# A graph layer on one core: 49 fixed groups of target nodes with computed beginnings, for 52 groups of edges

## The diff under test

A group is now a fixed window of 128 target rows of y (group w: rows 128 w to 128 w + 127, 49 of them), with 2304 edges that begin at a computed place at or before its first edge; edges outside the window are masked off. The beginnings come from every tenth edge's `dst`; SyncE then loads each window's `src` and `dst` with a register as the offset. Routing starts four steps later in the loop. The windows of y are read by plain DMAs of up to seven windows. A block has 25 steps, the last of one group, with a third count buffer. The product of rank counts and block one-hots is written in bf16. The path for edges that do not fit keeps its old grouping.

```diff
-GC = 16
-NG = 52
+GC = 18
+NG = 49
...
+LATE = 4
...
-QP = NG // 2
+QP = (NG + 1) // 2
...
+def place_of(q):
+    return 2 if q == QP - 1 else q % 2
+
+def of_step(q):
+    return range(min(2, NG - 2 * q))
...
-        prod = [rt(f"prod{k}", [128, NW]) for k in range(2)]
+        prod = [rt(f"prod{k}", [128, NW], BF16) for k in range(2)]
...
-            load_windows(sp, src_i, src)
+            sp.dma_start(dst_rows[:], dst[0:128 * ER].rearrange("(p c) -> p c", c=ER)).then_inc(r_ld, 16)
             for a, b in HALVES:
                 sp.dma_start(x_sb[a:b, 0:EARLY, 0:D], x_v[a:b, 0:EARLY]).then_inc(s_in0, 16)
...
+            sp.wait_ge(r_start, 1)
+            for w in range(NG):
+                begin = sp.value_load(starts[0:1, w:w + 1], min_val=0, max_val=E - GE)
+                for t, a in ((src_i, src), (dst_i, dst)):
+                    sp.dma_start(t[:, w * GC:(w + 1) * GC], a[bass.ds(begin, GE)].rearrange("(p c) -> p c", c=GC)).then_inc(r_win[int(w >= BEGIN)], 16)
             for a, b in HALVES:
                 sp.dma_start(x_sb[a:b, EARLY:NS, 0:D], x_v[a:b, EARLY:NS]).then_inc(s_in, 16)
...
-                gp.indirect_dma_start(yy[:, g, 0:2 * D], None, y_table,
-                                      bass.IndirectOffsetOnAxis(ap=window_ix[:, g:g + 1], axis=0)).then_inc(w_in[g // WL], 16)
+                gp.dma_start(yy[:, a:whole, 0:2 * D], y_table[a * 128:whole * 128].rearrange("(w p) d -> p w d", p=128)).then_inc(w_in[k], 16)
...
-                for t in range(2):
-                    mm = pe.matmul(ps[:, par, t * 256:(t + 1) * 256], oht[:, buf, t, :], ohs[:, buf, t, :], start=True, stop=True)
+                for t in of_step(q):
+                    mm = pe.matmul(ps[:, BANK[place_of(q)], t * 256:(t + 1) * 256], oht[:, buf, t, :], ohs[:, buf, t, :], start=True, stop=True)
...
+            then(v.tensor_tensor(below[:].rearrange("p (w k b) -> p w k b", w=NG, b=2),
+                                 row_w[:].rearrange("p (a k b) -> p a k b", a=1, b=2).to_broadcast(over_w),
+                                 iota_w[:].rearrange("p (w a b) -> p w a b", a=1, b=2).to_broadcast(over_w), ALU.is_lt))
+            then(v.tensor_reduce(row_n[:], below[:].rearrange("p (w k) -> p w k", w=NG), mybir.AxisListType.X, ALU.add))
+            v.sem_inc(r_rows, 1)
+            v.wait_ge(pe_rows, 1)
+            then(v.tensor_scalar(start_f[:], ps[0:1, 4, 0:NG], float(ROW), -float(ROW), ALU.mult, ALU.add))
+            then(v.tensor_scalar(starts[:], start_f[:], 0.0, float(E - GE), ALU.max, ALU.min))
+            v.sem_inc(r_start, 1)
...
+            def prepare(w0, w1):
+                a, b = w0 * GC, w1 * GC
+                v.wait_ge(r_win[int(w0 > 0)], 32 * (w1 - w0))
+                then(v.tensor_scalar(nb_i[:, a:b], src_i[:, a:b], (NS + 1) / 2, 1.0 / NS, ALU.add, ALU.mult))
...
+                then(v.tensor_scalar(held[:, a:b], vd[:, a:b], 1.0, 128.0, ALU.max, ALU.min))
+                then(v.tensor_tensor(valid[:, a:b], held[:, a:b], vd[:, a:b], ALU.is_equal))
+                then(v.tensor_tensor(blk[:, a:b], blk[:, a:b], valid[:, a:b], ALU.mult))
...
-            run_mixed(v, [(AHEAD, NS, stats1), (1, NG, pick_rank), (AHEAD, NS, stats2),
-                          (AHEAD + 3, NS, xt_low), (0, NG, hot_block), (1, NG, sum_rank), (AHEAD + 4, NS, keys), (0, NG, count_own), (0, NG, values), (1, NG, hot_rank), (AHEAD + 4, NS, low)],
-                      AHEAD + 7, {NG + 1: windows, NG + 2: fit})
+            run_mixed(v, [(AHEAD, NS, stats1), (LATE + 1, NG, pick_rank), (AHEAD, NS, stats2),
+                          (AHEAD + 3, NS, xt_low), (LATE, NG, hot_block), (LATE + 1, NG, sum_rank), (AHEAD + 4, NS, keys), (LATE, NG, count_own), (LATE, NG, values), (LATE + 1, NG, hot_rank), (AHEAD + 4, NS, low)],
+                      AHEAD + 7, {2: first_part, 4: second_part, LATE + NG + 1: checks})
+            fit()
```

More of the change, by code:

```diff
@@ L14 @@
 E = 106250
-GC = 16
-NG = 52
+GC = 18
+NG = 49
 GE = 128 * GC
 EC = NG * GC
+FC = 16
+FG = 52
+FE = 128 * FC
+EF = FG * FC
+ROW = 10
+ER = E // 128
+NR = ER // ROW
+NR2 = NR + 1
+BEGIN = 10
+LATE = 4
 NI = NS // 2
 NW = NI * GC
-QP = NG // 2
+QP = (NG + 1) // 2
 RING = 8
@@ L25 @@
 NE, H = 32, 64
-LAST = (NG - 1) * GC
-TWICE = NG * GE - E
 YW = 2 * D + 2
 W1_AT = -(-NE * (D + 1) // YW)
-FREE = 25
+FIRST = 14080
+FREE = FIRST // YW
 PG = 80
@@ L37 @@
 XB = 8
-WL = 5
-BEHIND = 2736
+WL = 7
+BEHIND = 4288
 AHEAD = 1
@@ L134, in gps_layer @@
         mhalf = sb("mhalf", [128, 1])
-        pcol = sb("pcol", [128, 1])
         nobody = sb("nobody", [128, XR])
-        twice = sb("twice", [128, GC])
         iota_b = sb("iota_b", [128, 256], BF16)
-        window_ix = sb("window_ix", [128, NG], U32)
+        starts = sb("starts", [1, NG], I32)
         fits = sb("fits", [1, 1], I32)
@@ L156, in gps_layer @@
         base_f = rt("base_f", [128, NG])
-        win_f = rt("win_f", [128, NG])
+        valid = rt("valid", [128, EC], BF16)
+        row_n = rt("row_n", [128, NG])
+        start_f = rt("start_f", [1, NG])
+        iota_w = rt("iota_w", [128, 2 * NG], BF16)
+        row_w = rt("row_w", [128, NR2], BF16)
         iota_i = rt("iota_i", [128, NW], BF16)
@@ L195, in gps_layer @@
         routing.close()
-        sb("first_windows", [128, NG * D])
+        sb("first_windows", [128, FIRST])
         phase = ExitStack()
@@ L208, in prep_buffer @@
             return prep.enter_context(nc.sbuf_tensor(name, [128, EC], dt))
+        dst_rows = prep.enter_context(nc.sbuf_tensor("dst_rows", [128, ER], I32))
+        row_i = prep.enter_context(nc.sbuf_tensor("row_i", [128, NR], I32))
+        below = prep.enter_context(nc.sbuf_tensor("below", [128, NG * NR2], BF16))
         src_i, dst_i, nb_i, blk_i = (prep_buffer(n, I32) for n in ("src_i", "dst_i", "nb_i", "blk_i"))
-        tile_f, half_f, first_d = (prep_buffer(n) for n in ("tile_f", "half_f", "first_d"))
+        tile_f, half_f = (prep_buffer(n) for n in ("tile_f", "half_f"))
+        held = prep_buffer("held", BF16)
         w_raw = prep.enter_context(nc.sbuf_tensor("w_raw", [128, 2, 2, 2 * D], F32))
@@ L233, in gps_layer @@
         phase.close()
-        pb("last_windows", [128, NG * (D + 2)])
-        cnt_T = [pb(f"cnt_T{k}", [128, 2, 2, 128], F32R) for k in range(2)]
+        pb("last_windows", [128, NG * YW - FIRST])
+        cnt_T = [pb(f"cnt_T{k}", [128, 2, 2, 128], F32R) for k in range(2)] + [pb("cnt_T2", [128, 1, 2, 128], F32R)]
         phase.close()
@@ L252, in gps_layer @@
         phase.close()
-        sb("behind_sums", [128, NG * (D + 2) + 2 * 512])
+        sb("behind_sums", [128, NG * YW - FIRST + 2 * 512 + 256])
         fst = sb("fst", [NB, 2, 6])[:]
@@ L284, in gps_layer @@
         cr = sb("cr", [NB, 2])[:]
-        src2 = pb("src2", [128, EC], I32)
-        dst2 = pb("dst2", [128, EC], I32)
-        srcf = pb("srcf", [128, EC])
+        src2 = pb("src2", [128, EF], I32)
+        dst2 = pb("dst2", [128, EF], I32)
+        srcf = pb("srcf", [128, EF])
         nodes = pb("nodes", [128, PASS, NB])
@@ L328, in gps_layer @@
         alone_a, alone_v, alone_gp = sem("alone_a"), sem("alone_v"), sem("alone_gp")
-        r_ld, r_pad, r_v, pe_base, r_fit, pe_fit = (sem(n) for n in (
-            "r_ld", "r_pad", "r_v", "pe_base", "r_fit", "pe_fit"))
+        r_ld, r_pad, r_v, pe_rows, r_fit, pe_fit = (sem(n) for n in (
+            "r_ld", "r_pad", "r_v", "pe_rows", "r_fit", "pe_fit"))
+        r_rows, r_start = sem("r_rows"), sem("r_start")
+        r_win = [sem(f"r_win{k}") for k in range(2)]
         r_oh, r_pre, pe_rk, r_prod, r_r, r_ohr, v_val, pe_rt, a_rv, r_ready = (sem(n) for n in (
@@ L345, in gps_layer @@
         in_v = tokens_in.rearrange("(t p) d -> p t d", p=128)
+        BANK = (0, 1, 7)
         HALVES = ((0, 112), (112, NB))
@@ L350, in load_edges @@
         def load_edges(eng, t_src, t_dst, done):
-            last = E - (NG - 1) * GE
-            rows = last // GC
+            last = E - (FG - 1) * FE
+            rows = last // FC
             for t, w in ((t_src, src), (t_dst, dst)):
[L355 to L366, removed]
+                eng.dma_start(t[:, 0:(FG - 1) * FC].rearrange("p (g c) -> p g c", c=FC),
+                              w[0:(FG - 1) * FE].rearrange("(g p c) -> p g c", p=128, c=FC)).then_inc(done, 16)
+                eng.dma_start(t[0:rows, (FG - 1) * FC:EF],
+                              w[(FG - 1) * FE:(FG - 1) * FE + rows * FC].rearrange("(p c) -> p c", c=FC)).then_inc(done, 16)
+                eng.dma_start(t[rows:rows + 1, (FG - 1) * FC:(FG - 1) * FC + last - rows * FC],
+                              w[(FG - 1) * FE + rows * FC:E].rearrange("(p c) -> p c", p=1)).then_inc(done, 16)
         @block.sync
         def _(sp):
-            load_windows(sp, src_i, src)
+            sp.dma_start(dst_rows[:], dst[0:128 * ER].rearrange("(p c) -> p c", c=ER)).then_inc(r_ld, 16)
             for a, b in HALVES:
@@ L415, in _ @@
             gp.memset(nobody[:], 0.0).then_inc(r_pad, 1)
```

(142 more changed lines are left out.)

1 line of the change is left out of this document (removed).

## The computation

```python
xn = layernorm(x)                              # x: 6250 nodes x 256; 106250 edges, sorted by dst
agg = segment_sum(xn[dst], src); cnt = segment_sum(1, src)    # rows named by dst, added into nodes src
x = x + xn @ W1.T + b1 + (agg / max(cnt, 1)) @ W2.T + b2      # graph convolution
x = x + linear_attention(xn, Wq, Wkv, Wproj) + bproj          # elu + 1, 8 heads
xf = layernorm(x); e = argmax(xf @ router_w.T + router_b)     # 32 experts, 256 -> 64 -> 256
x = x + relu(relu(xf @ w1[e] + b1[e]) @ w2[e] + b2[e])
```

## The kernel as it stood

| | |
|---|---|
| time, median of 3 runs (lowest to highest) | 1389.17 us (1387.8 to 1389.46) |
| the profiled execution's own time / its span | 1388.3 us / 1385.6 us |
| busy share of the span: TensorE, VectorE, ScalarE, GpSimd | 94%, 81%, 49%, 33% |
| chain that ended last: TensorE, VectorE, issue | 70%, 17%, 8% |

### Profiler output for the unedited kernel

The page is one execution under the profiler, slowest core; times in us unless marked ns, Lnnn a source line. Parts: engine busy times, 40 slices in busy tenths (PEclk is TensorE's granted clock), DMA queues, the critical chain, the costliest instruction groups (busy, mean ns, idle before and its releaser), DMA issues.

```text
span 1385.6 us, 34694 instructions
## 1 busy us (share of the span) xinstructions
PE 1296.9 (94%) x9990; PEld 1169.6 (84%) x9990; DVE 1127.3 (81%) x4265; ACT 676.6 (49%) x1531; POOL 450.6 (33%) x649
## 2 busy tenths in 40 slices
PE   1999999999899999999999999999999999985994
PEld 0788888888679999999999999999999999974773
DVE  5999999998997788888888888888777888864773
ACT  1566666666124444444444444444444444433772
POOL 3233443333671022222222222222222222223775
PEclk9999999999899999999999999999999999996998
DMA  9411111111689200000000000000000000043651
GB/s 221 71 41 40 44 41 40 44 44 46 168 205 278 62 9 8 8 8 8 8 8 8 8 8 8 11 12 8 8 8 8 8 8 8 8 130 101 200 173 39
DMA packets 66973, 74.66 MB, mean 54 GB/s; under 512 B 22626, under 2 KB 50128, under 8 KB 66741
## 3 DMA queue, kind: packets, MB, share of 16 engines
q1 hardware_dynamic: 41702, 45.87, 12.7%
q0 software_dynamic: 17728, 26.61, 7.0%
q10 hardware_dynamic: 7504, 1.74, 0.6%
HBM read 37.78 MB, written 40.44 MB: 56 GB/s over the span
## 4 chain that ended last, share of the span: by engine, by line
PE 70%; DVE 17%; issue 8%; DVEq 1%; DMA 1%; POOL 1%; ACT 0%; POOLq 0%; ACTq 0%
PE ps L898 23%; PE ps L899 22%; PE ps L888 10%; DVE ohr L1132 4%; PE ps L1028 3%; DVE vals L1110 3%; PE ps L809 3%; PE ps L1037 3%; PE ps L792 2%; PE ps L1018 2%; DVE x_sb L1279 1%; DVE den L1212 1%; DMA dst_i<-in_dst 1%; DVE yt L1168 1%; PE ps L908 1%
## 5 line engine op out<-in xcount | busy, mean ns | idle before, releaser
L898 PE MATMUL ps<-yy,cnt_T 128*126 128x258 f32 x2600 | 700.9, 303 | 7.3 <-DVE x_sb L1279 5.8
L899 PE MATMUL ps<-yy,cnt_T 128*126 128x256 f32 x2600 | 647.6, 281 | 0.0
L718 ACT CAST cnt_T<-ps 128x512 fp32r<-128x512 f32 x650 | 379.8, 588 | 429.7 <-PE ps L888 426.8
L898 PEld LDWEIGHTS ps<-yy,cnt_T 128*126 128x126 f32 x2600 | 488.0, 188 | 17.2 <-DVE x_sb L1279 9.6
L899 PEld LDWEIGHTS ps<-yy,cnt_T 128*126 128x126 f32 x2600 | 487.7, 188 | 0.0
L1250 DVE TENSOR_SCALAR ohs<-iota_b,cols 128x256 bf16<-128x256 bf16 x1300 | 379.9, 293 | 0.0
L1249 DVE TENSOR_SCALAR oht<-iota_b,cols 128x128 bf16<-128x128 bf16 x1300 | 333.6, 257 | 9.7 <-PE ps L888 3.7
L888 PE MATMUL ps<-ohs,oht 128*128 128x256 bf16 x1300 | 250.2, 277 | 0.0
L568 POOL TENSOR_SCALAR fve<-x_sb 125x1 f32<-125x1 f32 x50 | 13.6, 273 | 349.3 <-DVE x_sb L1294 313.9
L1274 DVE TENSOR_SCALAR cm<-ps 125x2 f32<-125x2 f32 x25 | 4.0, 160 | 127.3 <-PE ps L899 127.3
L888 PEld LDWEIGHTS ps<-ohs,oht 128*128 128x128 bf16 x1300 | 79.5, 98 | 28.7
(11 more groups left out here) (195 smaller groups left out, 2068.3 us busy)
## 6 DMA issues: line engine op xcount, KB each, us to landing
y_table<-yt SPq DMA_DIRECT2D x50, 250.0 KB
tokens_in<-nobody SPq DMA_DIRECT2D x2, 5200.0 KB, 29.6
xs<-tokens_in SPq DMA_DIRECT2D x40, 260.0 KB, 2.9
x_sb<-in_x SPq DMA_DIRECT2D x1, 4928.0 KB
w_sb<-in_w SPq DMA_DIRECT2D x1, 2088.1 KB
w_sb<-in_w SPq DMA_DIRECT2D x1, 2048.0 KB
out<-ys,xs POOLq DMA_INDIRECT x80, 2.5
yy<-y_table,window_ix POOLq DMA_INDIRECT x52, 3.7
```

The source lines that it names most:

```text
L718: act.copy(cnt_T[par][:].rearrange("p t h n -> p (t h n)"), ps[:, par, :]).then_inc(a_cn, 1)
L898: pe.matmul(ps[0:NB + 1, 2 + h, 0:D + 2], w, yy[:, g, D:YW], start=(first and t == 0), stop=False)
L899: mm = pe.matmul(ps[0:NB + 1, 2 + h, 0:D], w, yy[:, g, 0:D], start=False, stop=(last and t == 1))
```

## Expected

The prediction took TensorE to bound the sums and VectorE the routing stage. Terms of -47, +34 to 49 and +6 to 25 us summed to -7 to +27 us; it predicted 1397 us, range 1360 to 1428.

## Measured

The edit cost 3.5% of the run time.

| | before | after |
|---|---|---|
| median (lowest to highest), us | 1388.49 (1387.66 to 1389.46) | 1438.28 (1435.33 to 1438.93) |
| span of the profiled execution, us | 1385.6 | 1436.2 |
| first block of the sums begins, us | 413.9 | 502.9 |
| one block of the sums, us | 32.6 | 30.95 |
| VectorE, TensorE busy share | 81%, 94% | 78%, 88% |

The changed kernel takes 1.0354 times as long (95% interval 1.0336 to 1.0372), 50 us more. The range given was 1360 to 1428 us: the direction was right, and the size was outside the range.

The account below looks back on a forecast made before the run.

Parts of the forecast that it names:

- step 5 of the routing loop begins later: Start of routing: step 5 would start at 82 to 97 us where it started at 48, adding 34 to 49 us.
- wider routing steps, and one more of them behind step 5: Routing loop, bound by VectorE: 48 steps left at 6.1 to 6.5 us for 47 at 6.1, adding 6 to 25 us.
- Three groups less in each block save 47 us, all on the path: Neighbour sums, bound by TensorE: 75 groups fewer over 25 blocks at 0.63 us each, saving 47 us.
- The half-filled last step: Last step of each block of the neighbour sums: it would cost TensorE nothing extra.
- Computing the beginnings lets the loads start at 17 us: Kernel start: destinations land and are compared and summed for 49 beginnings, then SyncE starts its loads at 17 us.
- A window costs 1.2 to 1.5 us of SyncE, 59 to 73 us for all: SyncE's window loads: one register load, two transfers of 0.43 us and register work each, 59 to 73 us for 49.
- VectorE waits for all windows after step 4, then needs 6 us: Routing loop: VectorE waits for all windows after step 4, then prepares 39 windows in some 6 us before step 5.
- x behind the window loads can hold step 7 a little more: The rest of x, queued behind the window loads, with 23.5 us of issue, can delay step 7; no size given.
- The narrower product may return up to 0.4 us a group: Reduction in a routing step: the narrower product may return up to 0.4 us of about 0.5 us for wider steps.
- The strongest way to the other side, a window in 0.7 us: SyncE's queue takes a window in about 0.7 us, loads end near 50 us; with faster reduction, about 1362 us total.

## Review

### Why the prediction had the direction right and the size wrong

The main cause of the 50 us: the 49 windows are loaded one after another from one instruction queue, 1.57 us each, and VectorE, which every later step needs, waits for the last of them, 53.7 us without an instruction. With all windows taken by four transfers at a fixed stride, and everything behind them as changed, the kernel took 1370.0 us for 1438.3, less than the 1390.2 of the kernel before beside it.

In the profiled executions the account is: sums begin 89.0 us later, sums 42 us shorter, some 4 us more behind them, +50.6 us of span. The steps of the routing loop are read from the writes of `ohI`, one a step, first of the kernel before (step 5, then all), then of the changed one:

```profile
48.26 0.71 DVE L1093 TENSOR_TENSOR ohI<-blk,iota_i 128x400 bf16<-128x400 bf16 x1
L1093 DVE TENSOR_TENSOR ohI<-blk,iota_i x52: 329/382/1600, 21.1 to 327.4; 128x400 bf16<-128x400 bf16 x52
```

```profile
104.67 0.39 DVE L1147 TENSOR_TENSOR ohI<-blk,iota_i 128x450 bf16<-128x450 bf16 x1
L1147 DVE TENSOR_TENSOR ohI<-blk,iota_i x49: 381/389/922, 40.5 to 417.5; 128x450 bf16<-128x450 bf16 x49
```

The 89.0 us are

| | forecast, us | measured, us | how read |
|---|---|---|---|
| step 5 of the routing loop begins later | 34 to 49 | 56.4 | 48.26 to 104.67 |
| the rest of x arrives late | "a little more", not in the sum | 11.5 | one step of 17.9 us where the other 46 take 6.4 on average |
| wider routing steps, and one more of them behind step 5 | 6 to 25 | 22.2 | 46 steps in 279.2 us before; 47 in 312.9 - 11.5 after |
| work between routing and sums | 0 | -1.1 | what is left to 89.0 |

Point by point:

- *Three groups less in each block save 47 us, all on the path.* Right in kind, 42 us in size. A block fell from 32.63 to 30.95 us, 0.56 us a group. The forecast divided the whole block by 52 groups, 0.63 us, but what a block does once does not shrink with the number of groups: by the starts of the count products a step of two groups as a rule takes 1.19 us in either kernel, 0.60 us a group, and 1.9 us of a block's 32.8 come once. The second block gained nothing at all (32.5 us in both). The half-filled last step cost only half a step, as forecast.
- *Computing the beginnings lets the loads start at 17 us.* Right: 17.9.
- *A window costs 1.2 to 1.5 us of SyncE, 59 to 73 us for all.* This term was too small: 1.57 us, 77.1 us for all. It added the records of the register load (0.28 + 0.15 us) to two transfers and allowed up to 0.2 us for register work, but the records do not cover the whole cost. With constant offsets, and so without the register loads and the arithmetic behind them, a window took 0.95 us, and 49 x 0.62 = 30 us went; that kernel took 1406.1 us. So an offset from a register cost 0.62 us of the queue, and the load's two recorded pieces show 0.42. For this the Trainium skill's page "DMA: Bandwidth & Descriptors", section "Latency and other measured facts", gives a floor of about 600 ns per `tensor_load`; the runs agree with it (0.62 us, the register arithmetic included), though the load itself is recorded as 0.27 us. The forecast had the row and not the spacing of two such rounds.
- *VectorE waits for all windows after step 4, then needs 6 us.* Right in kind: it idled 53.7 us. From the end of that wait to step 5 it took 8.4 us, 6.9 of them the preparation. With the windows' 77.1 us and 1.3 us until the last one had landed, step 5 began 56.4 us later, above the 34 to 49 of the forecast.
- *x behind the window loads can hold step 7 a little more.* This is the step that failed in the sum: the wait was named and put at nothing, and it cost 11.5 us. VectorE waited 9.0 us, and the pipeline behind it refilled in 2.5 more. The forecast had the issue of x in view (23.5 us in the kernel before), but what VectorE waits for is its landing. In the changed kernel the issue ended at 111.9 us, VectorE needed x at 117.9, and x was there at 126.9, 31.8 us after its issue began. By the issue alone, 23.5 us less 6 of preparation and 12 for two steps, some 5 us were to be expected. With x issued from ScalarE's queue and nothing else altered, the kernel took 1423.9 us, inside the range given, and the sums began 11.8 us earlier.
- *The narrower product may return up to 0.4 us a group.* It returned nothing. The reduction took 976 ns in bf16 and 983 ns in f32 for 450 columns, and the kernel with the product in f32 again took 1434.6 us. Counting on it put the low end of that term at 6 us, and it was 22. The Trainium skill's page "VectorE: DVE Perf Modes", section "The perf-mode tier table (the rule you actually need)", lists `tensor_reduce` at its plain rate for bf16 and fp32 alike; these two rows agree.
- *The strongest way to the other side, a window in 0.7 us.* It did not come: even with no register at all a window took 0.95 us, and that kernel was still 1.2% slower than before.

With the measured terms, 56.4 + 11.5 + 22.2 - 42, less the 1.1 us, the forecast's own sum gives 47 us, 1436 us. So the path was read rightly, and the direction came of it. Two terms lay beyond what the forecast allowed (56.4 us for at most 49, 11.5 us for nothing), the saving was 5 us short, and the wider steps lay near the upper end of theirs. The 4 us behind the sums are not an effect of the change that any run shows. The experts' stage, identical in all kernels, took 124.2 to 130.0 us in the profiles of the kernel before, the changed one and its four variants, and it went with how long TensorE's granted clock stood at 0.50 at its start: 9 us in the profile with 124.2, 13 in the kernel before (125.6 us) and 22 in the changed one (130.0).

Behind the loads the change itself is worth having: with them cheap, 42 us of sums stand against 22 us of wider steps, and the kernel with four transfers is 1.6% faster than before (ratio 0.984, 0.9815 to 0.9866). Step 5 begins 9.8 us earlier there, and x, still late, takes that back. That kernel leaves out the edges that a fixed stride misses. A form of the loads that reads computed beginnings and is as cheap was not tried.

### What to carry to other kernels

This loop, which reads an offset into a register and issues small transfers, cost its issue and not its bytes: 0.62 us for the register and 0.48 us for each transfer, while the DMA engines were 13% busy. Count such a loop in rounds of its queue, start to start, look for the engine that waits for its last turn, and ask what else stands behind it in the same queue. A wait that a forecast names must get a number, or the sum is too kind by just that much; and for a large load it is the landing that counts, not the end of its issue (here 15 us apart).

### What the runs showed of the hardware that was not expected

- A transfer from constant offsets was issued every 0.48 us (recorded as 0.43); the two transfers with an offset from a register started 0.43 us apart (recorded as 0.33 and 0.38 us). The register form was no slower to issue, and its price lay in getting the offset.
- The 98 window transfers of 9 KB each landed 1.7 us after issue (median), so in the wait of 53.7 us only the last of them counted.
- While TensorE had nothing to do, its granted clock was 0.50 between 60 and 100 us, the lower of its two levels (1.2 GHz); it was 0.76 and 0.74 on average in the two stretches of 20 us behind, and 1.00 (2.4 GHz) from 140 to 420 us. In the kernel before it was 1.00 up to 340 us. VectorE bounds the routing steps: from step 5 on it waited 2.7 us in all for TensorE's products, for 3.0 us in the kernel before, so the low clock explains little of the later start. In the experts' stage it shows: the profile with 22 us at 0.50 there took 130.0 us, that with 9 us 124.2.
